# Tokens of two groups turned through a DRAM scratch and VectorE in a routed two-layer kernel

### What does this kernel compute?

```python
# layer 0, by condition c of the sequence
out_nr  = gelu(x @ w1_nr  + b1_nr)  @ w2_nr  + b2_nr      # c == 0
out_tsr = gelu(x @ w1_tsr + b1_tsr) @ w2_tsr + b2_tsr     # c == 1
h = gelu(x @ w1_sr + b1_sr)                               # c == 2, 256 wide
out_sr  = gelu(h @ w2_sr + b2_sr) @ w3_sr + b3_sr
y = x + (the branch of c)
n = (y - mean(y)) * rsqrt(var(y) + 1e-5)
x1 = n * gamma + beta
# layer 1, by expert e of the sequence (8 experts, 512 wide)
h = gelu(x1 @ Wi[e] + bi[e])
r = h @ Wo[e] + bo[e] + x1
out = (r - mean(r)) * rsqrt(var(r) + 1e-12) * gamma[e] + beta[e]
```

### Which lines change?

For groups 5 and 6 the normalised tokens are written to a DRAM scratch of the kernel's own (one transfer of 256 KB) and read back as 32x32 blocks (four transfers of 64 KB); VectorE turns the blocks into `nT`, and ScalarE copies `nT` to `x1T`. TensorE's four transposes of each of these groups go away. ScalarE's copy of them moves to one step of the loop later, ahead of the last GELUs of that step. On SyncE's queue the loads of the input weights 20 to 27 are issued in pairs around the round trips, and the stores of groups 0 to 2 move behind them.

```diff
--- before.py
+++ after.py
@@ -33,6 +33,7 @@
     SR = 2
     B = 32
     TURNED = 5
+    BOUNCED = (5, 6)
     LEAD = 3
     SLOTS = 8
     ALONE = N - G
@@ -79,6 +80,9 @@
         be1_row = sb("be1_row", [P, E, H])
 
         x_blocks = sb("x_blocks", [P, NG - TURNED, G, S])
+        n_dram = nc.dram_tensor("n_dram", [len(BOUNCED) * G, S, H], F32).ap()
+        n_blocks = sb("n_blocks", [P, len(BOUNCED), G, S])
+        nT = sb("nT", [P, G, S])
         xT = sb("xT", [P, 2, G, S])
         h_lo = sb("h_lo", [P, 2, G, S])
         h_hi = sb("h_hi", [P, 2, G, S])
@@ -113,6 +117,9 @@
         x_loaded = [None] + [sem(f"x_loaded{k}") for k in range(1, NG)]
         x_blocks_loaded = [sem(f"x_blocks_loaded{k}") for k in range(NG - TURNED)]
         xT_turned = sem("xT_turned")
+        n_bounced = {n: sem(f"n_bounced{n}") for n in BOUNCED}
+        n_blocks_loaded = {n: sem(f"n_blocks_loaded{n}") for n in BOUNCED}
+        nT_turned = sem("nT_turned")
         w_in_loaded = sem("w_in_loaded")
         w_hi_loaded = sem("w_hi_loaded")
         w_mid_loaded = sem("w_mid_loaded")
@@ -207,6 +214,18 @@
                                  x[n * G:(n + 1) * G, :, cols].rearrange("n (m t) h -> t (n m) h", t=B)
                                  ).then_inc(x_blocks_loaded[n - TURNED], 16)
 
+            def bounce_out(n):
+                sp.wait_ge(n_ready, n * G + G)
+                sp.dma_start(n_dram[(n - 5) * G:(n - 4) * G].rearrange("n s h -> s n h"), n_tok[:, n % 2]).then_inc(n_bounced[n], 16)
+
+            def bounce_in(n):
+                sp.wait_ge(n_bounced[n], 16)
+                for b in range(P // B):
+                    cols = slice(b * B, b * B + B)
+                    sp.dma_start(n_blocks[cols, n - 5].rearrange("t n (m h) -> t (n m) h", h=B),
+                                 n_dram[(n - 5) * G:(n - 4) * G, :, cols].rearrange("n (m t) h -> t (n m) h", t=B)
+                                 ).then_inc(n_blocks_loaded[n], 16)
+
             def load_w_first(n):
                 _, br = load_values(sp, "sp_br", branch, n * G, G, BR - 1)
                 if n >= 3:
@@ -267,11 +286,21 @@
             load_w_hid(3 * G + 2, 2)
             load_w_first(7)
             load_x_blocks(7)
-            for g in range(1, NG):
-                if 2 <= g < NG - 2:
-                    load_w_hid((g + 2) * G, G)
-                if g < NG - 1:
-                    store((g - 1) * G, G)
+            load_w_hid(4 * G, G)
+            load_w_hid(5 * G, 2)
+            bounce_out(5)
+            load_w_hid(5 * G + 2, 2)
+            bounce_in(5)
+            load_w_hid(6 * G, 2)
+            bounce_out(6)
+            load_w_hid(6 * G + 2, 2)
+            bounce_in(6)
+            store(0, G)
+            store(G, G)
+            load_w_hid(7 * G, G)
+            store(2 * G, G)
+            for g in range(3, NG - 2):
+                store(g * G, G)
             store((NG - 2) * G, G)
             sp.wait_ge(y1_by_pool, 1)
             store(N - 4, 2, N - 3)
@@ -575,8 +604,9 @@
                     output(i + 1, ex[1], after_mid=True)
                     hidden(i + 3)
                     output(i + 2, ex[2])
-                    pe.wait_ge(x1T_copied, 2 * n - 2)
-                    transpose_n(n - 1)
+                    if n - 1 not in BOUNCED:
+                        pe.wait_ge(x1T_copied, 2 * n - 2)
+                        transpose_n(n - 1)
                     hidden(i + G)
                     next_ex = load_tile_experts(g + 1)
                     if n + 1 < NG:
@@ -639,8 +669,11 @@
                                      scale=cols0[:, GAMMA:GAMMA + 1]).then_inc(x1T_copied, 1)
 
             def copy_x1T(n):
-                act.wait_ge(x1T_done, 2 * n + 2)
-                nc.scalar.activation(group(x1T, n), p_t[:], ACT.Identity, bias=cols0[:, BETA:BETA + 1],
+                if n in BOUNCED:
+                    act.wait_ge(nT_turned, n - 5 + 1)
+                else:
+                    act.wait_ge(x1T_done, 2 * n + 2 if n < 5 else 12)
+                nc.scalar.activation(group(x1T, n), nT[:] if n in BOUNCED else p_t[:], ACT.Identity, bias=cols0[:, BETA:BETA + 1],
                                      scale=cols0[:, GAMMA:GAMMA + 1]).then_inc(x1T_copied, 2)
 
             def gelu_hidden(i, e):
@@ -688,12 +721,17 @@
                     gelu_hi(n)
                     gelu_hidden(i + 1, ex[1])
                     gelu_hidden(i + 2, ex[2])
+                    if n - 2 in BOUNCED:
+                        copy_x1T(n - 2)
                     gelu_fin(n)
                     gelu_hidden(i + 3, ex[3])
-                    copy_x1T(n - 1)
+                    if n - 1 not in BOUNCED:
+                        copy_x1T(n - 1)
                 else:
                     gelu_hidden(i + 1, ex[1])
                     gelu_hidden(i + 2, ex[2])
+                    if n - 2 in BOUNCED:
+                        copy_x1T(n - 2)
                     if n == NG + 1:
                         copy_x1T(NG - 1)
                     gelu_hidden(i + 3, ex[3])
@@ -774,10 +812,19 @@
                 for j in range(G):
                     nc.vector.bn_aggr(mv0[:, n % 2, j, :], stats0[:, j, :]).then_inc(mv0_ready, 1)
 
+            def turn_n(n):
+                if n - 1 in BOUNCED:
+                    dve.wait_ge(x1T_copied, 2 * n)
+                dve.wait_ge(n_blocks_loaded[n], 16 * (P // B))
+                nc.vector.transpose(flat(nT), flat(n_blocks[:, n - 5])).then_inc(nT_turned, 1)
+
             def norm0(n):
                 par = n % 2
                 if n >= 2:
-                    dve.wait_ge(x1T_done, 2 * n - 2)
+                    if n - 2 in BOUNCED:
+                        dve.wait_ge(n_bounced[n - 2], 16)
+                    else:
+                        dve.wait_ge(x1T_done, 2 * n - 2)
                     dve.wait_ge(residual_ready, n - 1)
                 dve.wait_ge(rstd0_ready, 2 * n + 2)
                 for j in range(G):
@@ -868,6 +915,8 @@
                 take_stats1(2 * g + 1)
                 gather_stats1(2 * g + 1)
                 finish_pair(2 * g, ex)
+                if n - 1 in BOUNCED:
+                    turn_n(n - 1)
                 if n < NG:
                     norm0(n)
                 if g == NG - 3:
```

### What did one profiled run look like?

How to read it: one execution, slowest core, us unless ns; L and a number is a source line. 1 busy time by engine, 2 the same in 40 slices (tenths; PEclk the granted TensorE clock), 3 DMA queues, 4 the chain that set the end, 5 groups by cost and what they waited for, 6 DMA issues and landing times.

```text
span 97.9 us, 3181 instructions
## 1 busy us (share of the span) xinstructions
PE 91.8 (94%) x762; PEld 87.8 (90%) x762; DVE 69.7 (71%) x281; ACT 65.0 (66%) x192; POOL 60.3 (62%) x109
## 2 busy tenths in 40 slices
PE   5999999999999999999999999999999999999910
PEld 5996757999989999999999999999999999999900
DVE  2252495976560999798859947898589985978871
ACT  0735776784778889757984788489837567757600
POOL 4007976359999199839972979189408929405260
PEclk9999999999999999999999999999999999999999
DMA  1999999999998996787477979936464531030322
GB/s 41 281 308 315 207 306 388 320 309 375 384 412 307 371 305 140 203 254 126 113 211 142 245 194 371 371 123 184 135 192 114 159 123 46 0 107 0 109 59 57
DMA packets 24645, 20.56 MB, mean 210 GB/s; under 512 B 7986, under 2 KB 19506, under 8 KB 24498
## 3 DMA queue, kind: packets, MB, share of 16 engines
q1 hardware_dynamic: 24192, 20.08, 67.6%
q10 hardware_dynamic: 434, 0.27, 1.2%
HBM read 18.24 MB, written 2.10 MB: 208 GB/s over the span
## 4 chain that ended last, share of the span: by engine, by line
PE 87%; DVE 5%; issue 3%; POOLq 1%; POOL 1%; DVEq 0%
PE p_hid L476 27%; PE p_out L499 26%; PE p_last L449 7%; PE p_lo L412 6%; PE p_last L508 4%; PE p_t L465 3%; PE p_lo L439 3%; PE p_lo L440 2%; PE p_hi L420 2%; DVE tok L805 1%; PE p_hi L426 1%; PE p_t L392 1%; PE p_out L412 1%; PE p_out L420 1%; DVE stats L889 1%
## 5 line engine op out<-in xcount | busy, mean ns | idle before, releaser
L649 ACT ACTIVATE hidT<-p_hid,b_hid 128x128 f32<-128x128 f32 x128 | 36.6, 372 | 12.7 <-PE p_hid L476 11.8
L476 PE MATMUL p_hid<-x1T,w_hid 128*128 128x128 f32 x256 | 33.9, 275 | 0.0
L476 PEld LDWEIGHTS p_hid<-x1T,w_hid 128*128 128x128 f32 x256 | 31.1, 192 | 0.1
L499 PE MATMUL p_out<-wo_sb,hidT 128*128 x200 | 26.6, 276 | 0.1
L499 PEld LDWEIGHTS p_out<-wo_sb,hidT 128*128 128x128 f32 x200 | 24.3, 192 | 0.5 <-issue 0.5
L301 POOL TENSOR_TENSOR tok<-tok,b_last 128x128 f32<-128x128 f32 x32 | 13.6, 460 | 6.3 <-DMA b_last<-in_rows_dram 6.3
L306 POOL TENSOR_TENSOR rstd<-mv,minus_half 128x4 f32<-128x4 f32 x7 | 7.1, 1015 | 14.6 <-DVE mv L775 14.6
L330 POOL TENSOR_TENSOR rstd<-mv,minus_half 128x2 f32<-128x2 f32 x14 | 11.2, 801 | 7.0 <-DVE mv L801 6.9
L323 POOL TENSOR_TENSOR tok<-tok,bo_row 128x128 f32<-128x128 f32 x32 | 14.0, 467 | 1.2 <-DVE bo_row L846 1.2
L784 DVE TENSOR_SCALAR n_tok<-tok,mv,rstd 128x128 f32<-128x128 f32 x28 | 10.2, 426 | 1.4 <-POOL rstd L306 1.4
L315 POOL TENSOR_TENSOR tok<-n_tok,gb_row 128x512 f32<-128x512 f32 x8 | 10.2, 1270 | 0.9 <-DVE n_tok L759 0.8
(11 more groups left out here) (97 smaller groups left out, 113.2 us busy)
## 6 DMA issues: line engine op xcount, KB each, us to landing
w_hid<-in_wi_dram SPq DMA_DIRECT2D x32, 256.0 KB, 5.2
wo_sb<-in_wo_dram SPq DMA_DIRECT2D x1, 2048.0 KB, 9.6
tok<-in_x_dram SPq DMA_DIRECT2D x7, 256.0 KB, 5.0
out_dram<-tok SPq DMA_DIRECT2D x7, 256.0 KB, 3.1
w_first<-in_w_dram SPq DMA_DIRECT2D x20, 64.0 KB, 3.8
wo_early<-in_wo_dram SPq DMA_DIRECT2D x4, 256.0 KB, 7.3
x_blocks<-in_x_dram SPq DMA_DIRECT2D x12, 64.0 KB, 2.6
bo_row<-in_rows_dram SPq DMA_DIRECT2D x1, 512.0 KB, 7.7
```

What stands on the lines that cost most here:

```text
L476: mm = nc.tensor.matmul(p_hid[i % 2][:, k, :], w_hid[:, i % SLOTS, k * P:(k + 1) * P], x1T[:, i, :], start=True, stop=True)
L499: mm = nc.tensor.matmul(out_at, hidT[:, i % 2, k, :], second, start=(k == 0 and i < N - 1), stop=(k == KI - 1))
L649: nc.scalar.activation(hidT[:, i % 2, k, :], p_hid[i % 2][:, k, :], ACT.Gelu, bias=b_hid[:, bass.ds(e, 1), k]).then_inc(hidT_ready, 1)
```

### How fast was the old version?

| | |
|---|---|
| median of 3 runs | 100.15 us (99.61 to 100.22) |
| profiled execution | 99.67 us, span 97.9 us |
| PE busy | 91.8 us, 94% |
| DVE busy | 69.7 us, 71% |
| ACT busy | 65.0 us, 66% |
| POOL busy | 60.3 us, 62% |
| share of PE in the chain that ended last | 87% |
| ScalarE copy of a turned group, L643 | 7 times, 778 ns each |

### What did the forecast say?

TensorE was taken to bound the kernel's middle, matmul after matmul through groups 5 and 6. The sum was 100.15 - 0.88 + 0.1 = about 99.4 us, range 98.7 to 100.5 us.

### Did it help?

The edit saved 0.96% of the run time.

The kernel after takes 99.26 us in the median of 14 runs (98.50 to 99.82), the kernel before 100.11 us in 14 runs beside them (99.61 to 100.48). The ratio is 0.9904 with a 95% interval of 0.9884 to 0.9924: 0.96% faster. Ratios leave out executions more than 1.5% above the fastest of their kernel: one of ten where the transposes are put back and four of ten where the stores go first, which is why the ranges are given too.

What follows compares the result with a forecast made beforehand.

Steps and rivals of the forecast that it cites:

- The sum: TensorE's chain through groups 5 and 6: two visits of four transposes, 0.44 us each, go away, saving 0.88 us.
- Group 5 has room: Group 5's round trip: tokens ready at 56.1 us, wanted by the hidden product that starts at 69.4 us.
- Group 6 is tight, with half a microsecond to spare: Group 6's round trip: ScalarE's copy ends near 76.1 us, the product needing it starts at 76.6 us; most saving stays.
- 0.1 us taken off for small waits: Allowance for small waits that reduces the saving: 0.1 us added back to the forecast time.
- Order of transfers, extra VectorE work, moved copy: all free: VectorE's 1.4 us more and the copy ahead of the GELUs find idle time; later stores delay nothing the end needs.
- The way to the other side: Group 6's reads, queued behind 512 KB of weights, land 2 to 3 us later; TensorE stalls about 2 us; about 101.3 us.

### Why was the prediction right?

**The sum.** The prediction took two visits of four transposes, 0.44 us each, off a TensorE without gaps: 0.88 us. The trace has exactly that. From the turn of group 4 to the last sequence, before took 43.60 us and after 42.72 us. With transposes of a zero tile put back and everything else of the change kept, the stretch was 43.64 us and the kernel took 99.98 us. That is the main cause of the measured 0.85 us: before the change TensorE was busy 43.55 of 43.60 us in this part, so work taken off it came off the kernel's time. What each of the two groups gives is shown by the trace alone: with only group 5 sent through DRAM the stretch was 43.19 us, halfway, but the median was 99.28 us, as low as with both.

**The price of one transpose.** A transpose's row says 272 ns, but four of them behind each other advance TensorE's chain by 0.44 us, 0.11 us each, because matmuls overlap in the pipeline. Eight times the row's duration would have promised 2.2 us. The Trainium skill, "TensorE: Matmul & The Clock Gate", section "Part 4: PE-mode transpose", gives about 275 ns for a transpose in a kernel, in bf16; the rows here, in float32, agree with that duration, and show that it isn't the cost in a full stream. The same section says that a 128x128 transpose in one shot exists on TensorE alone; here the rest of it was done by the addresses of the reads, with VectorE turning 32x32 blocks.

**Group 5 has room.** Its tokens were said to be ready 13 us before the product that wants them, with the detour well inside that. It was, but less than it looked. Its write took 5.23 us where a store's 3.1 us had been assumed; VectorE waited 0.20 us for the reads, and ScalarE's copy ended at 68.19 us, 0.84 us ahead of the product that reads it (69.03 us).

**Group 6 is tight, with half a microsecond to spare.** True, and tighter: 0.26 us between the end of ScalarE's copy and the product that reads it. Counted back by the 0.67 us that this execution was late, the forecast steps stand as follows: reads landed at 74.4 us (forecast 74.5), VectorE's turn ended at 75.2 (75.3), ScalarE's copy ended at 76.1 (76.1). Part of this agreement is luck: group 6's tokens were ready 0.3 us later than forecast (67.4 for 67.1), and the write landed 2.54 us after its issue where a store's 3.1 us had been taken. The product started at 76.4, where 76.6 was forecast, and that is the difference: its start had been counted from a row of the chain of waits, which puts a group of matmuls about 0.2 us later than the timeline does (group 6's transposes in the kernel before: 68.97 in the one, 68.80 in the other; the product itself starts at 77.28 us in the timeline, and less 0.88 that is 76.4). A start compared with another engine's row has to come from the same view. The 0.1 us taken off for small waits did not show: TensorE was idle 0.04 us in the stretch, 0.05 before.

**Order of transfers, extra VectorE work, moved copy: all free.** Right. The new order of loads and stores alone took 100.00 us, ratio 0.9977 (0.9946 to 1.0007). Leaving out the transfers and VectorE's two turns gave 99.17 us and a stretch of 42.76 us, nothing better than with them. The 0.93 us of extra VectorE work went into idle time.

**The way to the other side.** The prediction put its risk in the reads of group 6 landing 2 to 3 us late, with a 2 us pause and 101.3 us. Late reads do stop TensorE, and a smaller delay is enough. With two stores issued ahead of these reads, VectorE's turn came only 1.17 us late, TensorE's stretch grew by 1.88 us, and executions took up to 101.34 us. Two steps differ from what was said: the delay came in issuing the reads (3.36 us for 1.92), not in their landing, and the GELU held behind the copy was not what TensorE waited for next; ahead of its next product stood a load of expert indices into its registers that took 1.17 us for 0.34. In the changed kernel, where the stores stand behind the reads, neither pause occurred.

### What carries over to other kernels?

Where one engine is busy without gaps, the gain of moving work off it is its step in that engine's stream (0.11 us per transpose), not the duration in its row (0.27 us), and a detour of 7 us through DRAM cost nothing here because it was started a stage early. Place such a detour's reads ahead of every transfer that nobody waits for: 512 KB of stores in front turned 0.26 us of room into a stretch 1.9 us longer. And when two chains are nearly equally long, the chain of waits may name either; the busy time of the limiting engine over one stretch says which one matters. The releaser that a view names for a wait is to be held against the program's order too: one named here had nothing to do with the instruction that waited.

### What did the hardware show that was not expected?

The same 256 KB write to DRAM took 5.23 us in one place and 2.54 us eleven microseconds later; six loads of 256 KB had been issued in the 4 us ahead of the first, two in the 3 us ahead of the second, and two followed each. That the loads ahead held it up is argued from this, not shown by a run. ScalarE's 128x512 copy took 821 ns when it read `nT` in SBUF and 777 ns when it read the PSUM bank. And a delay of 1.17 us at VectorE became 1.88 us at TensorE in the kernel with the stores first, 1.01 us of it up to the first product of group 6; the rest came behind that product, where a load of four indices into TensorE's registers took 1.17 us. TensorE's six other loads of expert indices in that kernel took 0.33 to 0.51 us each.
